# Max products issued behind the score tiles of an attention step, and maxima turned by a rounded product

## What was changed

In a step, the pair of max products of the next unit is issued behind the step's scores in place of in front of them. Pair 0 stays in front of the first step and the second step's pair now follows that step's scores, so steps 0 and 1 stand side by side. The first four value tiles are issued after step 5 in place of step 4. The joined maxima are written as rounded fp32 (`F32R`), and are turned by a product with a rounded copy of the identity in place of an fp32 transpose; GpSimd makes that copy once at the start.

```diff
+        ident_r = sb("ident_r", [P, P], F32R)
...
-        top_max = sb("top_max", [P, NH, NT // 2])
+        top_max = sb("top_max", [P, NH, NT // 2], F32R)
...
             pool.wait_ge(consts_done, 3)
+            nc.gpsimd.tensor_copy(ident_r[:, :], ident[:, :]).then_inc(consts_done, 1)
...
                 pe.wait_ge(max_joined, v + 1)
-                pe.transpose(psM[0:NT, 0:P], top_max[:, :, :].rearrange("p h t -> p (h t)"),
-                             ident[:, :]).then_inc(max_turned, 1)
+                if v == 0:
+                    pe.wait_ge(consts_done, 4)
+                pe.matmul(psM[0:NT, 0:P], top_max[:, :, :].rearrange("p h t -> p (h t)"), ident_r[:, :],
+                          start=True, stop=True).then_inc(max_turned, 1)
...
             for u in range(U):
+                if u + 1 < U:
+                    max_pair(u + 1, 0)
                 for t in range(NT):
-                    if u + 1 < U:
-                        max_pair(u + 1, t)
                     score_tile(u, t)
                     less_max(u, t)
+                    if u + 1 < U and t:
+                        max_pair(u + 1, t)
                     if u and t == 1:
                         denominators(u - 1)
-                    if t == 4:
+                    if t == 5:
                         for k in range(4):
                             pv_tile(u, k)
```

## The program it belongs to

```python
x = x + xattn(layernorm(x), ctx_1024, ctx_1024, ...)

def _L0_ffn_ref(x, Wq, Wkv, Ws, Wo, bo):        # x is layernorm(x), (2, 1024, 256)
    s = jax.nn.sigmoid(x @ Ws)
    vals, idx = jax.lax.top_k(s, TOPK)
    scores = jnp.zeros_like(s).at[bi, ti, idx].set(vals)
    q = (x @ Wq).reshape(b, t, H, DH).transpose(0, 2, 1, 3)
    kv = (x @ Wkv).reshape(b, t, 2, H, DH).transpose(2, 0, 3, 1, 4)
    k, v = (kv[0], kv[1])
    attn = jax.nn.softmax(jnp.einsum('bhid,bhjd->bhij', q * DH ** -0.5, k), axis=-1)
    out = jnp.einsum('bhij,bhjd->bhid', attn, v)
    proj = jnp.einsum('bhtd,hde->bhte', out, Wo) + bo[None, :, None, :]
    return jnp.einsum('bhte,bth->bte', proj, scores)
x = x + _L0_ffn_ref(layernorm(x), ...)
```

## Where the time went without the edit

| what | value |
|---|---|
| time, median of 3 runs | 450.81 us (449.7 to 459.77) |
| the profiled execution's own time | 452.78 us |
| its span | 451.0 us |
| mean granted clock of TensorE | 0.987 |
| TensorE products, busy | 436.6 us (97%) |
| VectorE busy | 298.5 us (66%) |
| GpSimd busy | 296.4 us (66%) |
| ScalarE busy | 212.9 us (47%) |
| value products (L1342) | 116.9 us, 512 of 598 ns |
| chain that ended last | TensorE 84% |

### One profiled run, no edit

One profiled execution on the slowest core, in us unless ns is written; L12 is line 12 of the kernel. 1 busy time (PEld: TensorE's weight loads), 2 busy tenths in 40 slices (PEclk: granted clock), 3 DMA queues, 4 the chain that ended last, 5 costly groups with the idle time before them and its releaser, 6 DMA issues.

```text
span 451.0 us, 7624 instructions
## 1 busy us (share of the span) xinstructions
PE 436.6 (97%) x2888; PEld 264.7 (59%) x2888; DVE 298.5 (66%) x536; ACT 212.9 (47%) x303; POOL 296.4 (66%) x163
## 2 busy tenths in 40 slices
PE   7978999999999999999999999999999999999996
PEld 7866757755555555555555555555555555544696
DVE  5774577755695759575777775757867695766542
ACT  2435573554454535454545545545455454536300
POOL 2281501496989698969887986889698969691000
PEclk9988999999999999999999999999999999999999
DMA  8700423772122212122221222122212122150632
GB/s 278 253 18 1 116 71 106 204 252 48 49 49 74 51 51 71 52 49 52 62 70 39 57 66 49 48 49 66 48 49 47 49 49 59 38 117 2 212 118 95
DMA packets 30374, 36.49 MB, mean 81 GB/s; under 512 B 13441, under 2 KB 19970, under 8 KB 29954
## 3 DMA queue, kind: packets, MB, share of 16 engines
q1 hardware_dynamic: 27936, 31.09, 24.6%
q0 software_dynamic: 1152, 4.19, 3.1%
q10 hardware_dynamic: 1250, 0.72, 0.6%
HBM read 18.95 MB, written 8.52 MB: 61 GB/s over the span
## 4 chain that ended last, share of the span: by engine, by line
PE 84%; DMA 3%; ACT 3%; POOL 3%; DVE 3%; SPq 1%; issue 1%; POOLq 1%; DVEq 0%; ACTq 0%
PE psO L1342 24%; PE psS L1315 18%; PE psM L1203 7%; PE psS L1326 6%; PE psM L1174 6%; PE psO L1174 5%; PE psO L1203 4%; POOL acc L504 3%; DMA x_sb<-in_x_dram 3%; PE psS L1373 3%; PE psS L1229 3%; PE psM L1373 2%; PE psO L1356 2%; PE psS L1118 1%; PE psO L1118 1%; DMA max_rows<-max_turn 1%
## 5 line engine op out<-in xcount | busy, mean ns | idle before, releaser
L504 POOL TENSOR_TENSOR acc<-acc,prob 128x1024 f32<-128x1024 f32 x90 | 218.4, 2426 | 13.2 <-POOL acc L504 0.5
L722 ACT ACTIVATE prob<-psS 128x1024 f32<-128x1024 f32 x128 | 131.4, 1027 | 100.1 <-PE psS L1326 100.0
L906 DVE TENSOR_REDUCE row_max<-psM 128x1 f32<-128x512 f32 x181 | 119.7, 686 | 68.7 <-PE psO L1203 39.6
L1342 PE MATMUL psO<-prob,v_raw 128*64 128x512 f32 x512 | 116.9, 598 | 0.0
L1342 PEld LDWEIGHTS psO<-prob,v_raw 128*64 128x64 f32 x512 | 33.9, 136 | 65.7 <-issue 60.0
L504 POOL TENSOR_TENSOR acc<-prob 128x1024 f32<-128x1024 f32 x15 | 36.0, 2397 | 39.2 <-ACT prob L722 39.2
L906 DVE TENSOR_REDUCE row_max<-psO 128x1 f32<-128x512 f32 x75 | 51.6, 688 | 2.0 <-PE psM L1203 0.4
L1326 PE MATMUL psS<-max_rows,minus 64*128 64x512 f32 x256 | 51.2, 389 | 0.3 <-DMA max_rows<-max_turn 0.3
L1315 PE MATMUL psS<-qk_hi 64*128 64x512 f32 x128 | 50.5, 395 | 0.4 <-ACT prob L722 0.4
L1315 PE MATMUL psS<-qk_hi,k_hi 64*128 64x512 f32 x128 | 50.5, 395 | 0.0
L1315 PE MATMUL psS<-qk_lo,qk_hi 64*128 64x512 f32 x128 | 50.0, 391 | 0.0
(11 more groups left out here) (188 smaller groups left out, 760.0 us busy)
## 6 DMA issues: line engine op xcount, KB each, us to landing
k_hi<-qk_hi SPq DMA_DIRECT2D x32, 128.0 KB, 2.2
k_lo<-qk_lo SPq DMA_DIRECT2D x32, 128.0 KB, 2.3
v_d<-xnT POOLq DMA_DIRECT2D x8, 512.0 KB, 4.0
v_raw<-v_d SPq DMA_DIRECT2D x16, 256.0 KB, 2.9
wide<-weight_d SPq DMA_DIRECT2D x32, 128.0 KB, 2.9
x_sb<-in_x_dram SPq DMA_DIRECT2D x4, 512.0 KB, 8.5
xnT<-in_x_t_dram SPq DMA_DIRECT2D x2, 1024.0 KB, 11.8
base_d<-x_sb SPq DMA_DIRECT2D x1, 2048.0 KB, 8.7
```

The costliest lines, as they stand in the source:

```text
L504: nc.gpsimd.tensor_tensor(acc[:, u % 2, :], *ins, ALU.add).then_inc(sum_done, 1)
L722: act.activation(prob[:, s % NPB, :], psS[:, s % 2, :], ACT.Exp, scale=SCALE).then_inc(exp_done, 1)
L906: dve.reduce_max(row_max[:, g, tile, half:half + 1], max_bank(v, m), AX.X).then_inc(max_found, 1)
L1342: mm = pe.matmul(unit_half(psO, 0)[rows(half), :], v_raw[u % NS][:, t, :], unit_half(prob[:, (NT * u + t) % NPB, :], half), start=(t == 0) ...
```

## On the chip

Change in run time: +5.5%.

The changed kernel took 476.23 us (median of 4 runs, 474.93 to 482.68) against 451.58 us (median of 4) for the kernel before: a ratio of 1.0551, with a 95% interval of 1.0489 to 1.0613. The profiled execution has a span of 475.1 us at a mean granted clock of 0.989, beside 451.0 us and 0.987 before, so the clock plays no part.

The account below looks back on a forecast made before the run. TensorE bounds the kernel (97% busy), with a run of steps paced by the loop through VectorE. Order and turning together gain 0.1 to 0.25 us a unit, times 15, or 1.5 to 4 us: 447.8 us, range 443.5 to 451.5.

Parts of the forecast that it names:

- no other engine becomes late: Value tiles (3.65 us), one step later, still give VectorE room for its other work; no size given for any delay.
- The slower outcome that the prediction did name, 459 us: VectorE's weighting between pairs 4 and 5, and late pairs, delay projection and turning 0.6 us a unit; over 2% slower: 0.04.
- The order of products: Max products issued behind a step's scores, in the 15 units searching a next unit's maxima: worth 0 to 0.15 us each.
- 0.3 gained at three pairs: Pairs 1, 2 and 6 find their bank free and load ahead: about 0.1 us each, 0.3 a unit.
- 0.2 to 0.3 lost before the projection: Pair 7 stands right before the projection, which wants both reductions of pair 6: a stall of 0.2 to 0.3 us.
- The turning: Turned maxima in one rounded pass take an estimated 0.1 us, from 0.21 to the next product, all on TensorE's path.

## Looking back

### Why the prediction was wrong

**What was forecast, and what came.** The forecast was a small gain, 450.8 to 447.8 us, with a range of 443.5 to 451.5; the kernel became 24.65 us slower.

**The main cause.** The loss is a collision of VectorE and GpSimd. In 13 of the 16 units VectorE subtracts two SBUF tiles, `o_lo` from `o_raw` and `o_hi`, right after the fourth reduction of maxima. Before, in one unit, that took 0.68 us at 216.90, and GpSimd began its first addition of the unit at 217.76. The new order puts the fourth reduction behind the second score tile, where the exponentials that the addition needs come just before it: in the same unit of the changed kernel the addition begins at 225.65, the subtraction at 225.98, and it takes 2.61 us. The reductions behind it come 1.9 us late, TensorE's next pair of max products stands idle for 1.64 us, and nothing gives that back, as TensorE bounds the kernel. TensorE has 13 such waits, 21.5 us together, where it had none. Three runs show it from three sides. With the subtraction moved two reductions earlier in the changed kernel it took 453.09 us. With GpSimd's first addition held back until the subtraction was done, and VectorE's order untouched, it took 451.02. In the kernel before, with the subtraction moved two reductions later, into the addition, a single run took 475.66 beside 451.51; the subtraction's own blocking is 1.17 of the 1.67 us that a unit lost there, and the rest isn't separated.

The Trainium skill, "SBUF — State Buffer", section "Who interferes with whom", states that a VectorE instruction with two SBUF inputs contends with a GpSimd instruction that reads SBUF, and that the one issued second is blocked until the first is done. The traces agree: the subtraction, issued 0.33 us behind the addition, ended at 228.59, 0.55 us after the addition (225.65 + 2.39 = 228.04). The reductions, whose input lies in PSUM, take 0.68 to 0.69 us beside the additions.

**The account.** A unit is measured from one copy of turned maxima to the next. Between the copies at 126.2 and 404.7 us the changed kernel passes 12 units in 23.2 us each; before, they took 21.5. That is 278.5 less 258.0, or 20.5 us. The last unit with the subtraction, which has no projection, took 21.4 us beside 19.0 (2.4 more), unit 0 22.7 beside 22.3 (0.4 more), unit 1, without the subtraction, 21.3 beside 21.5 (0.2 less), and the first turning came 1.2 us later. Together 24.3 us; the two spans differ by 24.1. Nothing ties the 1.2 us to the change: in the six traces of this study the start of that first copy varies from 77.5 to 83.4 us.

**The step that failed.** The prediction said that the first four value tiles, moved back by one step, leave VectorE room for its other work and that "no other engine becomes late". It gave no number for that, and its sum has no term for VectorE's subtraction, which measured 2.61 us in place of 0.68 and cost 1.8 us a unit (23.2 beside 21.4 with the collision taken away). The 0.68 us did not belong to the instruction but to a gap of GpSimd, which the subtraction had met with 0.18 us to spare (its end at 217.58, the addition at 217.76). The warning stood in the trace of before. VectorE's scaling of `o_raw`, of the same kind and size, has very different durations there:

```profile
L1001 DVE TENSOR_TENSOR o_raw<-o_raw,wide x16: 682/698/2896, 125.5 to 434.5; 128x512 f32<-128x512 f32 x16
146.97 0.68 DVE L1001 TENSOR_TENSOR o_raw<-o_raw,wide 128x512 f32<-128x512 f32 x1
168.47 2.90 DVE L1001 TENSOR_TENSOR o_raw<-o_raw,wide 128x512 f32<-128x512 f32 x1
```

A spread of four times in one form had to be explained before anything was moved past it. The slower outcome that the prediction did name, 459 us, was about another instruction of VectorE, the weighting of a unit between pairs 4 and 5 of the max products (counted from 0). It didn't come about: the weighting ran while TensorE was busy with the value tiles, and no pair waited for it.

**The order of products: in the forecast range, and next to nothing.** Cleared of the collision, the changed kernel takes 21.41 us a unit over the same 12 units, both with the subtraction moved earlier and with the addition held back, and the kernel before with only the rounded turning takes 21.45: the order is worth 0.04 us a unit. The forecast was 0 to 0.15, although its own terms (0.3 gained at three pairs, 0.2 to 0.3 lost before the projection) leave only 0 to 0.1. Both kinds of term show in the traces. At three pairs the exposed load of weights, about 0.1 us, was to vanish. It does at two of them: the scores follow the pair behind the value tiles at 0.23 us (213.73 to 213.96), where they followed a pair at 0.34 before (205.75 to 206.09), and so they do at the pair behind the denominators. The third, whose next product is that of the denominators, still takes 0.33 (224.34 to 224.67). And the score products that now stand directly behind the value tiles and the denominators take 0.34 themselves (212.70 to 213.04, 225.24 to 225.58). On the other side, with the subtraction moved earlier, the projection starts 0.60 us behind the last pair (204.87 to 205.47), 0.26 us over the 0.34 that the forecast gave to products alone. How these parts add up to 0.04 us isn't shown.

Outside the 12 units the order costs. In the last unit with the subtraction the turning waits 1.58 us for VectorE right behind the last pair, where it waited 0.65, and the unit of the cleared kernels takes 19.5 us beside 19.0 before. Unit 0 takes 22.7 beside 22.3, but with only the rounded turning it takes 22.5 already, so more than half of that isn't the order's. From the first copy of turned maxima to the last, the two cleared kernels take 320.5 us, the one with only the rounded turning 320.2, and the one before 320.7: gain and cost cancel, and in time the cleared kernels are level with the one before, with ratios of 1.0025 (0.9987 to 1.0064) and 0.9984 (0.9944 to 1.0024).

**The turning: right in kind, half the size.** 0.1 us each was forecast, an estimate that no row had measured; the start of the next product moved from 0.21 to 0.16 us behind it, 0.05 each. Alone it gave a ratio of 0.9961, 95% interval 0.9924 to 0.9998, which is faster but too wide to give the size.

### What to carry to other kernels

Before reordering, look in the trace for instructions of one form whose longest duration is some times the shortest, and find what the long ones overlap; such an instruction has a price that depends on its place. When products move by a step, list which VectorE instructions with two SBUF inputs and which GpSimd instructions that read SBUF will newly run side by side, and not only who waits on whose semaphore. A wait added on an engine with slack can be the cheapest repair: holding back GpSimd's first addition until one subtraction was done, some 1.1 us later in the unit, gave back the whole loss.

### What the runs showed of the hardware

A VectorE subtraction issued 0.33 us behind a GpSimd addition took 2.61 us in place of 0.68. Issued 1.1 us behind it, it took 1.85 (addition at 201.25, subtraction at 202.35). So the later it comes into the addition the less it waits: it pays what is left of the addition and then about its own length. The profile shows no wait for this; the blocked time counts as busy time of VectorE.

The size of the instruction doesn't matter for that. The weighting on 64x16 elements, which takes 0.17 us at its shortest, took 0.98 us in the kernel with the addition held back, and 2.33 us in the one with the subtraction moved earlier, each time up to the end of a running addition. It cost nothing there, since TensorE was busy with value products:

```profile
197.57 0.98 DVE L998 TENSOR_TENSOR weight<-rden,gate 64x16 f32<-64x16 f32 x1
```

```profile
199.38 2.33 DVE L997 TENSOR_TENSOR weight<-rden,gate 64x16 f32<-64x16 f32 x1
```

It goes the other way too. In the kernel before, the scaling at 146.97 and one of GpSimd's additions started in the same hundredth of a microsecond; the scaling took its 0.68 us, and that addition 2.90 in place of 2.39. At 168.47 the addition had started 0.02 us before, and kept its length (2.37 us), while the scaling took 2.90. GpSimd's additions in that trace:

```profile
L504 POOL TENSOR_TENSOR acc<-acc,prob x90: 2352/2386/2921, 92.1 to 405.1; 128x1024 f32<-128x1024 f32 x90
```
